# The second norm's scaling on ScalarE, one root and one shift for both norms of a step, fewer routing passes

**Trace summary.** One profiled execution on the slowest core, in us unless ns is written; L12 is line 12 of the kernel. 1 busy time (PEld: TensorE's weight loads), 2 busy tenths in 40 slices (PEclk: granted clock), 3 DMA queues, 4 the chain that ended last, 5 costly groups with the idle time before them and its releaser, 6 DMA issues.

```text
span 381.2 us, 7552 instructions
## 1 busy us (share of the span) xinstructions
PE 314.6 (83%) x1765; PEld 244.4 (64%) x1766; DVE 263.3 (69%) x760; ACT 185.4 (49%) x361; POOL 155.8 (41%) x186
## 2 busy tenths in 40 slices
PE   2838677688697776989999869999999999789960
PEld 2414335344363464868888768898888888678850
DVE  3687997998999878766665526566566665277752
ACT  4457798889975645253333313333333334435530
POOL 2082001157757677555675313333333333413440
PEclk9987998698866769999999969999999999989995
DMA  7699106071193142121222431111111111574513
GB/s 242 186 251 389 53 0 111 0 138 50 37 179 104 49 92 65 43 57 56 65 78 70 107 124 42 42 44 53 42 48 49 42 49 50 149 224 119 150 41 110
DMA packets 28905, 36.22 MB, mean 95 GB/s; under 512 B 4765, under 2 KB 21569, under 8 KB 28496
## 3 DMA queue, kind: packets, MB, share of 16 engines
q1 hardware_dynamic: 21712, 18.67, 18.6%
q0 software_dynamic: 6624, 16.86, 16.1%
q10 hardware_dynamic: 544, 0.39, 0.3%
HBM read 24.27 MB, written 12.09 MB: 95 GB/s over the span
## 4 chain that ended last, share of the span: by engine, by line
PE 49%; DVE 17%; issue 10%; ACT 10%; DMA 6%; SPq 3%; POOL 3%; DVEq 0%; ACTq 0%; POOLq 0%
PE bank L701 14%; PE bank L684 7%; PE bank L686 6%; PE bank L685 6%; PE bank L693 6%; DMA hrow<-choice_rows 2%; DMA choice_rows<-arena,X 2%; POOL choice_rows L477 2%; DVE bn L995 2%; PE bank L635 2%; DVE pmax L1070 2%; DVE arena L1087 1%; PE bank L610 1%; PE bank L594 1%; DMA X<-expert_rows 1%
## 5 line engine op out<-in xcount | busy, mean ns | idle before, releaser
L477 POOL DMA_INDIRECT choice_rows<-arena,X x71 | 69.9, 985 | 126.8 <-ACT arena L939 112.3
L701 PE MATMUL bank<-w,arena 128*128 x568 | 77.2, 280 | 1.8 <-DVE xTl L1330 1.0
L939 ACT ACTIVATE arena<-bank,X 128x128 f32<-128x128 f32 x71 | 26.1, 367 | 100.8 <-PE bank L701 100.8
L701 PEld LDWEIGHTS bank<-w,arena 128*128 128x128 f32 x568 | 70.7, 196 | 3.1 <-issue 3.0
L1328 DVE CAST xTh<-bank 128x128 fp32r<-128x128 f32 x71 | 20.6, 291 | 73.2 <-PE bank L635 72.1
L684 PE MATMUL bank<-w13h,xTh 128*128 x142 | 62.9, 443 | 5.6 <-DVE xTl L1330 5.6
L686 PE MATMUL bank<-w13h,xTl 128*128 x142 | 56.6, 398 | 0.0
L685 PE MATMUL bank<-w,xTh 128*128 x142 | 56.6, 398 | 0.0
L929 ACT ACTIVATE arena<-bank 128x512 f32<-128x512 f32 x71 | 42.3, 598 | 28.6 <-PE bank L686 28.5
L1337 DVE TENSOR_TENSOR arena<-arena,bank 128x512 f32<-128x512 f32 x71 | 48.1, 677 | 2.8 <-ACT arena L929 2.5
L693 PE MATMUL bank<-ident,arena 128*128 128x128 f32 x284 | 43.7, 277 | 1.8 <-DVE arena L1343 1.6
(11 more groups left out here) (181 smaller groups left out, 461.2 us busy)
## 6 DMA issues: line engine op xcount, KB each, us to landing
X<-expert_rows SPq DMA_DIRECT2D x71, 65.0 KB, 1.9
w13h<-in_w POOLq DMA_DIRECT2D x8, 512.0 KB, 8.2
w<-in_w POOLq DMA_DIRECT2D x8, 512.0 KB, 8.0
hrow<-choice_rows SPq DMA_DIRECT2D x7, 512.0 KB, 5.9
w<-in_w SPq DMA_DIRECT2D x1, 2048.0 KB, 12.0
out<-xs SPq DMA_DIRECT2D x7, 256.0 KB, 4.6
choice_rows<-arena,X POOLq DMA_INDIRECT x71, 2.4
expert_rows<-padrow SPq DMA_DIRECT2D x16, 65.0 KB, 4.2
```

Source lines behind the costliest of these rows:

```text
L477: pool.indirect_dma_start(y_d, bass.IndirectOffsetOnAxis(ap=X[b][:, C:C + 1].bitcast(U32), axis=0), yy[b][:], None, bounds_check=2 * TOKEN ...
L701: m = pe.matmul(pY, hhT[b % 2][:, k * P:(k + 1) * P], w2[:, bass.ds(off + k * P, P)], start=k == 0, stop=k == FB - 1)
```

**Starting point.**

- median of 3 runs: 381.51 us (381.5 to 384.74)
- the profiled execution's own time: 382.99 us
- its span: 381.2 us
- PE busy: 314.6 us (83%)
- DVE busy: 263.3 us (69%)
- ACT busy: 185.4 us (49%)
- POOL busy: 155.8 us (41%)
- chain that ended last: PE 49%, DVE 17%, issue 10%, ACT 10%, DMA 6%

**Task.**

```python
h = _layernorm(x) * (1 + ca) + sa                       # norm 1
# attention: mix with the previous token, k, v, sigmoid(r), then a scan over the tokens:
def step(carry, kv):
    q2 = jnp.maximum(p + w, k_t)
    f1 = jnp.exp(p + w - q2)
    f2 = jnp.exp(k_t - q2)
    return ((f1 * a + f2 * v_t, f1 * b + f2, q2), y)
x = x + ga * attn(h)
h = _layernorm(x) * (1 + cb) + sb                       # norm 2
m, sel = jax.lax.top_k(h @ gate_w.T, 2)                 # 2 of 8 experts
m1 = m[:, :1]                                           # and so again for the second choice
factor1 = jnp.maximum(jnp.abs(logits), m1)
mask1 = (m1 - logits) / factor1 > 0.02
p1 = jax.nn.softmax(jnp.where(mask1, -jnp.inf, logits), axis=-1)
for e in range(E):
    out = out + wte[:, e:e + 1] * ((silu(h @ w1[e].T) * (h @ w3[e].T)) @ w2[e].T)
x = x + gb * out

def _layernorm(x, axis=-1, eps=1e-05):
    return (x - m) / jnp.sqrt(v + eps)                  # mean and variance of 128 channels
```

**Change tried.** DVE's norm2 is gone. ACT scales each tile of the second norm straight from pAttn by a scale and a bias, as it does for the first norm, and copies pAttn to xs (x1) behind that. The variances of both norms of a step stand side by side, so that one Ln and one Exp on ACT, and one shift (-mean * rstd) on DVE, serve both; the shift stands between DVE's two scans of the step. Behind the last step ACT does the root, the load of the Silu table, the four scalings and the copy, in that order. In routing, the comparison with the best is done as a difference (at least 0) that is also the softmax's argument, and max(|logit|, best) is taken as max(-logit, best), in one pass for each choice; a round has 13 stages where it had 14.

```diff
@@ -141,14 +141,11 @@
 
         xs = sb("xs", [P, TOKENS // P, C])
         bn1 = sb("bn1", [P, TILES, 6])
-        mv1 = sb("mv1", [P, TILES, 2])
-        lnv1 = sb("lnv1", [P, TILES])
-        rstd1 = sb("rstd1", [P, TILES])
-        shift1 = sb("shift1", [P, TILES])
         bn2 = sb("bn2", [P, TILES, 6])
-        mv2 = sb("mv2", [P, TILES, 2])
-        lnv2 = sb("lnv2", [P, TILES])
-        rstd2 = sb("rstd2", [P, TILES])
+        mv = sb("mv", [P, 2, TILES, 2])
+        lnv = sb("lnv", [P, 2, TILES])
+        rstd = sb("rstd", [P, 2, TILES])
+        shift = sb("shift", [P, 2, TILES])
         xn = sb("xn", [P, TILES, C])
         xn2 = sb("xn2", [P, TILES, C])
         hT = sb("hT", [P, 2, SEQS, T + 1])
...
@@ -171,13 +168,11 @@
 
         LL = sb("LL", [P, 2, PAIRT, E])
         top = sb("top", [P, 2, PAIRT])
-        eq = sb("eq", [P, 2, PAIRT, E])
         pick = sb("pick", [P, 2, PAIRT, E])
         pbest = sb("pbest", [P, 2, PAIRT])
         hot = sb("hot", [P, 2, PAIRT, E])
         hots = sb("hots", [P, PAIRT, E], BF16)
         dif = sb("dif", [P, 2, PAIRT, E])
-        mag = sb("mag", [P, 2, PAIRT, E])
         lim = sb("lim", [P, 2, PAIRT, E])
         keep = sb("keep", [P, 2, PAIRT, E])
         dexp = sb("dexp", [P, 2, PAIRT, E])
...
@@ -251,6 +246,7 @@
             eng.sem_inc(S(f"settled_{eng.engine.name}"), 1)
 
         RANK_AT, PLAN_AT = 5, 7
+        STAGES, DIF_STAGE = 13, 8
 
         block = ctx.enter_context(nc.Block())
 
...
@@ -777,27 +773,33 @@
             act.activation(edecay[:], par[:, 0:1], ACT.Exp).then_inc(S("edecay_ready"), 1)
             act.wait_ge(S("eps_ready"), 1)
 
-            def inv_std(c, mv, lnv, rstd, moments, logged, ready):
-                act.wait_ge(S(moments), c + 1)
-                act.activation(lnv[:], mv[:, :, 1], ACT.Ln, bias=eps[:, 0:1]).then_inc(S(logged), 1)
-                act.wait_ge(S(logged), c + 1)
-                act.activation(rstd[:], lnv[:], ACT.Exp, scale=-0.5).then_inc(S(ready), 1)
-
-            def std1(c):
-                inv_std(c, mv1, lnv1, rstd1, "moments1_ready", "lnv1_ready", "rstd1_ready")
-
-            def std2(c):
-                inv_std(c, mv2, lnv2, rstd2, "moments2_ready", "lnv2_ready", "rstd2_ready")
-
-            def norm(c, dst, rstd, shift, ready):
+            def inv_std(done, c1, c2):
+
+                which = slice(0 if c1 is not None else 1, 2 if c2 is not None else 1)
+                if c1 is not None:
+                    act.wait_ge(S("moments1_ready"), c1 + 1)
+                if c2 is not None:
+                    act.wait_ge(S("moments2_ready"), c2 + 1)
+                act.activation(lnv[:, which, :], mv[:, which, :, 1], ACT.Ln, bias=eps[:, 0:1]).then_inc(S("lnv_ready"), 1)
+                act.wait_ge(S("lnv_ready"), done)
+                act.activation(rstd[:, which, :], lnv[:, which, :], ACT.Exp, scale=-0.5).then_inc(S("rstd_ready"), 1)
+
+            def norm(c, which, rows, dst, known, ready):
+
+                act.wait_ge(S("shift_ready"), known)
                 for k in range(TILES):
-                    m = act.activation(dst[:, k, :], xs[:, bass.ds(c * TILES + k, 1), :], ACT.Identity,
-                                       scale=rstd[:, k:k + 1], bias=shift[:, k:k + 1])
+                    m = act.activation(dst[:, k, :], rows(k), ACT.Identity,
+                                       scale=rstd[:, which, k:k + 1], bias=shift[:, which, k:k + 1])
                 m.then_inc(S(ready), 1)
 
-            def norm1(c):
-                act.wait_ge(S("shift1_ready"), c + 1)
-                norm(c, xn, rstd1, shift1, "xn_ready")
+            def norm1(c, known):
+                norm(c, 0, lambda k: xs[:, bass.ds(c * TILES + k, 1), :], xn, known, "xn_ready")
+
+            def norm2(c, known):
+                norm(c, 1, lambda k: pAttn[:, k * P:(k + 1) * P], xn2, known, "xn2_ready")
+
+            def take_x1(c):
+                act.activation(xs[:, bass.ds(c * TILES, TILES), :], til(pAttn[:]), ACT.Copy).then_inc(S("x1_ready"), 1)
 
             def factors(c, buf, n):
 
...
@@ -837,17 +839,15 @@
             def step(c, odd=False):
                 is0, has1, has2, has = step_kind(c)
                 buf = par_of(c, odd)
-                if has2:
-                    std1(c + 2)
-                if not is0:
-                    act.wait_ge(S("moments2_ready"), c)
-                    act.activation(xs[:, bass.ds((c - 1) * TILES, TILES), :], til(pAttn[:]), ACT.Copy)\
-                        .then_inc(S("x1_ready"), 1)
-                    std2(c - 1)
+                if has2 or not is0:
+                    inv_std(c + 3, c + 2 if has2 else None, None if is0 else c - 1)
                 if has:
                     factors(c, buf, 1)
+                if not is0:
+                    norm2(c - 1, c + 3)
+                    take_x1(c - 1)
                 if has2:
-                    norm1(c + 2)
+                    norm1(c + 2, c + 3)
                 if has:
                     act.wait_ge(S("r_ready"), c + 1)
                     act.activation(rabs[:], pR[:], ACT.Abs).then_inc(S("rabs_ready"), 1)
...
@@ -888,26 +888,26 @@
                         .then_inc(S("negated"), 1)
 
             def likely(r):
-                act.wait_ge(S("dif_ready"), r + 1)
+                act.wait_ge(S("route_step"), r * STAGES + DIF_STAGE)
                 w = window(r)
                 act.activation(dexp[:, :, w, :], dif[:, :, w, :], ACT.Exp).then_inc(S("dexp_ready"), 1)
 
             step.engine = act
-            std1(0)
-            norm1(0)
+            inv_std(1, 0, None)
+            norm1(0, 1)
             act.wait_ge(S("mods_fixed"), 1)
             modulate1(0, 0, first=True)
-            std1(1)
-            norm1(1)
+            inv_std(2, 1, None)
+            norm1(1, 2)
             act.wait_ge(S("edges_ready"), 1)
             factors(0, 0, 0)
             modulate1(1, 1, first=True)
             front(step)
             likely(ROUNDS - 2)
-            act.wait_ge(S("stats2"), NCH)
-            act.activation(xs[:, (NCH - 1) * TILES:, :], til(pAttn[:]), ACT.Copy).then_inc(S("x1_ready"), 1)
-            std2(NCH - 1)
+            inv_std(NCH + 3, None, NCH - 1)
             act.preload_act_table(ACT.Silu)
+            norm2(NCH - 1, NCH + 3)
+            take_x1(NCH - 1)
 
             def rows_last():
 
...
@@ -999,34 +999,25 @@
                 dve.wait_ge(S(told), c + 1)
                 settle(dve)
                 for k in range(TILES):
-                    m = dve.bn_aggr(mv[:, k, :], bn[:, k, :])
+                    m = dve.bn_aggr(mv[:, which, k, :], bn[:, k, :])
                 m.then_inc(S(ready), 1)
 
             def stats1(c):
-                stats(c, lambda k: xs[:, bass.ds(c * TILES + k, 1), :], bn1, mv1, "stats1", "moments1_ready")
+                stats(c, 0, lambda k: xs[:, bass.ds(c * TILES + k, 1), :], bn1, "stats1", "moments1_ready")
 
             def stats2(c, go):
-                stats(c, lambda k: pAttn[:, k * P:(k + 1) * P], bn2, mv2, "stats2", "moments2_ready", go)
-
-            def shift(c, sh, mv, rstd, known, ready):
-                dve.wait_ge(S(known), c + 1)
-                dve.scalar_tensor_tensor(sh[:], mv[:, :, 0], -1.0, rstd[:], ALU.mult, ALU.mult)\
-                    .then_inc(S(ready), 1)
-
-            def shift1_(c, first=False):
-                if not first:
-                    dve.wait_ge(S("xn_ready"), c)
-                shift(c, shift1, mv1, rstd1, "rstd1_ready", "shift1_ready")
-
-            def norm2(c, go):
-
-                dve.wait_ge(S("rstd2_ready"), c + 1)
-                for t in range(TILES):
-                    m = dve.tensor_scalar(xn2[:, t, :], xs[:, bass.ds(c * TILES + t, 1), :], mv2[:, t, 0:1],
-                                          rstd2[:, t:t + 1], ALU.subtract, ALU.mult)
-                    if t == TILES // 2:
-                        go()
-                m.then_inc(S("xn2_ready"), 1)
+                stats(c, 1, lambda k: pAttn[:, k * P:(k + 1) * P], bn2, "stats2", "moments2_ready", go)
+
+            def shifts(known, c1, c2):
+
+                which = slice(0 if c1 is not None else 1, 2 if c2 is not None else 1)
+                dve.wait_ge(S("rstd_ready"), known)
+                if c1 is not None and not (isinstance(c1, int) and c1 == 0):
+                    dve.wait_ge(S("xn_ready"), c1)
+                if c2 is not None and not (isinstance(c2, int) and c2 == 0):
+                    dve.wait_ge(S("xn2_ready"), c2)
+                dve.scalar_tensor_tensor(shift[:, which, :], mv[:, which, :, 0], -1.0, rstd[:, which, :],
+                                         ALU.mult, ALU.mult).then_inc(S("shift_ready"), 1)
 
             dve.wait_ge(S("x_first"), 16)
             stats1(0)
...
@@ -1074,7 +1065,7 @@
 
                 dve.tensor_tensor(seq2(z[:]), seq2(pK[:]), pmax[:, :, 0:T], ALU.subtract).then_inc(S("z_ready"), 1)
 
-            def states(c, buf, go):
+            def states(c, buf, go, norms):
```

(44 more changed lines are left out.)

**Estimate beforehand.** No engine alone was taken to bound the front's steps, and PE to bound the untouched experts. Steps 2 and 4 (+2.2), the two last steps (-1.0) and the handover (+0.7) gave +1.9 us: 383.4 us, range 377.0 to 388.0.

**After the run.** The kernel now needs 1.5% more time.

The kernel before took 381.5 us (median of 4 runs, 379.44 to 384.74), the changed kernel 386.42 us (median of 4, 384.83 to 388.14). The ratio is 1.0153 with a 95% interval of 1.0105 to 1.0201: slower by 1.5%, with 4.9 us between the medians. A ratio in this document is the recorded one, over fast runs alone, and need not be the quotient of the two medians beside it (here 1.013). The profiled execution took 386.33 us (span 384.6 us), that of before 382.99 us.

A forecast was written before the change was run, and what follows sets the result against it.

The forecast's parts named there:

- Within 1%: Whole kernel: time changes by no more than 1% against the kernel before; chance 0.47.
- slower by over 1%: Whole kernel: time rises by more than 1% against the kernel before; chance 0.31.
- slower end: Whole kernel: rexp late in all seven steps at 1.1 us each, handover paying its full 1.6 us; 390.8 us.
- a late rexp: Seven steps with a second norm: ACT's rexp, for which DVE's denominator waits, comes late; each step pays 1.1 us.
- a handover that pays in full: Handover to the experts: the full 1.6 us of ACT's scaling is lost.
- ACT gains 1.1 us a step net: ACT in the front's steps: scalings add 1.6 us, one Ln/Exp pair saves 0.5 us.
- steps 2 and 4: Steps at 50 and 80 us: chain lies on ACT, +1.1 us each, 2.2 us together.
- Step 3: Step at 65 us: chain is DVE's, its gain used up by the later rexp; 0.
- Step 5: Step at 97 us: chain is DVE's, its gain used up by the later rexp; 0.
- steps 6 and 7: The front's two last steps: no norm1 there, -0.5 us each, -1.0 us together.
- +0.7 us: Handover: 1.6 us of scaling between table load and first silu, with DVE's 1.1 us back; +0.7 us.

**Why the prediction was right in its range and wrong in its steps.**

The prediction gave 383.4 us, 377.0 to 388.0, most likely within 1% of before. Measured: 386.4 us against 381.5, slower by 1.5%. The range held it. "Within 1%" had been given 0.47 and "slower by over 1%" 0.31, and it was the second. Its account of a slower end rested on a late rexp (an exponential on ACT) in every step and on a handover that pays in full. The second came true, the first does not set the steps, so that the range held is in part luck.

**The main cause.** The front has steps 0 to 7, of which 1 to 7 have a second norm and 2 to 5 negations of expert weights on ACT. In each step the four scalings of the second norm now stand on ACT (1.5 us) between the moments (mean and variance) and h2T, the modulated second norm that ACT hands to PE, and PE's logits, transposes and attention stand behind h2T in PE's own order. With the scalings moved back to DVE, and the copy of x1 back in front of the root, the kernel took 377.2 us, 0.9% below the kernel before, and the part from the first second-norm statistics to the first down matmul of the experts took 117.2 us instead of 123.6; of these 6.4 us 5.9 lie in steps 1 to 4 and 1.5 in the way from the last statistics to the experts, while steps 5 to 7 were 1.0 longer. When four scalings whose results nobody reads were added to that kernel at the same place on ACT, this part took 123.4 us again, and the kernel 383.9 us.

**ACT at the limit.** The prediction said that ACT gains 1.1 us a step net: in the windows its busy time rose by 1.46, 0.85, 2.05 and 0.52 us in steps 1 to 4, 1.2 on average. It took ACT's row as what sets steps 2 and 4, at +1.1 us each. The direction was right, and they cost 1.37 and 1.75 us; but the first logits matmul came only 0.37 and 0.64 us later after the statistics there, and the rest was lost behind it.

**The steps left out.** The failed step is the one that followed the chain of waits only where it happened to lie. Step 3 was set to 0, as its chain lay on DVE, and step 1 got no term. They cost 1.34 and 1.33 us, as much as the others, so that 2.7 us were missing from the sum. Step 5 was set to 0 too, and was -0.20. A chain on DVE in the kernel before does not mean that ACT had 1.5 us to spare: the slack of the path beside it has to be read as well.

**Which wait carries the loss.** The prediction named rexp, for which the denominator on DVE waits. It does come late: that wait was 0.6 us in all in the kernel before and 6.8 in the changed one. Moving rexp ahead of the first norm's scaling cut it to 1.6 us and moved none of steps 1 to 4 by more than 0.02 us, though DVE then waited 4.0 us longer for the next piece of ACT's row. Moving the second modulation (which writes h2T) ahead of the negations changed no work and left the wait for rexp at 6.8 us; it shortened steps 2, 3 and 4 by 2.1, 1.0 and 1.1 us, and the kernel took 381.1 us, a ratio of 0.998 to the kernel before. PE had waited 4.0 us for h2T before, waited 11.9 us in the changed kernel and 6.8 in this one.

**The clock, which the sum had no term for.** In steps 1 to 4 the time from the statistics to the first logits matmul grew from 39.8 to 41.6 us, but that from there to the next statistics from 19.9 to 23.9. In step 2 the eight logits matmuls took 1.87 us instead of 1.30, behind 3.57 us without a matmul instead of 2.41; in step 3 the granted clock was 0.71 instead of 0.79, and they took 1.88 instead of 1.41. The levels are 1.2 and 2.4 GHz, and 0.71 is a mean of both. With idle matmuls put into PE's waits the clock of step 3 was 0.90 and the step took 16.69 us instead of 17.39, though its logits began no earlier after the statistics (11.13 us in both). That is 0.70 of the 1.34 us that this step had lost; in the kernel before the same matmuls changed it by 0.02 us. The page "TensorE: Matmul & The Clock Gate" of the Trainium skill, section "What's actually happening", states that the throttled state is the default and activity releases it. The trace of step 3 agrees, by these numbers. Over the four steps the clock seems the smaller part of what the scaling costs: against the kernel with the scaling back on DVE they lost 4.0 us ahead of the first logits matmul, where PE waits for ACT, and 1.9 behind it, where the slow matmuls stand. Nor were the idle matmuls a gain of the same size over the whole: they ran too long in steps 2 and 4, step 5 and the handover grew by 1.0 and 1.2 us, and only 1.6 of the 123.6 us were saved.

**The last steps.** -1.0 us was predicted for steps 6 and 7, from DVE's shorter row; measured -1.94 and -0.10. With the scaling on DVE and the rest of the change kept, step 6 took 14.81 us instead of 16.28. So most of that gain belongs to the shared root, the merged routing and the shift between the scans (and to the clock, 0.88 instead of 0.69 in it), not to the scaling's move; which of them gives it was not tried.

**The handover.** +0.7 us was predicted for the way from the last statistics to the experts, DVE's saving set against ACT's 1.6 us; measured +1.61. The first silu waits for ACT alone and began 1.6 us later after the statistics than in the kernel before, so that the saving on DVE bought nothing. With only the handover put back this part took 9.75 us instead of 11.63.

**The sum.** The terms were 2.2 - 1.0 + 0.7 = +1.9 us; in their places stand 3.1 - 2.0 + 1.6, then 2.7 for steps 1 and 3, and -0.2 for step 5, which is +5.2 us; the untouched ends differ by -1.8 in the two traces.

**What to carry to other kernels.**

Before work is moved to the engine with the lower busy share, look where in that engine's program order it lands, and who stands behind it on a third engine: 1.5 us of ACT work in front of what PE waited for cost 1.2 to 1.9 us in each of steps 1 to 4, although ACT was the less busy engine over the span (49% against DVE's 69%). A change made of several parts is worth taking apart: the shared root, the earlier shift and the merged passes alone gave a ratio of 0.991, where the whole change had 1.015. If the work has to be there, put what the other engine waits for first: one swap of two pieces of ACT's row brought the changed kernel back to the time of the kernel before (a ratio of 0.998, 0.993 to 1.003) without removing anything.

**What the runs showed of the hardware that was not expected.**

- A late input of PE was paid twice: once as waiting, and once as a lower clock behind it. In step 1 PE did not wait for the input of the logits in the kernel before, and stood idle for 1.68 us there in the changed kernel; the granted clock of the step was 0.88 instead of 1.00, and the two matmuls of x into the attention's bank took 1.91 us instead of 1.02. Idle matmuls in these waits brought the clock back to 1.00 and those two to 1.02 us. Which matmuls run slow depends on where the slow stretch falls: in step 3 of the kernel before it covered a projection (2.06 us) and part of the logits (1.41 us), and the matmuls of x behind them were fast (1.02 us); in the changed kernel it went on through the logits (1.88 us) and those of x (1.74 us).
- The steps repeat far better than the kernel. Steps that an experiment left alone agreed within 0.1 us as a rule, but the time up to step 1 was 33.3 to 35.9 us and that behind the handover 222.0 to 226.9 us over ten traces whose kernels hardly differ there. The second of these spreads is as large as the effect under study. The granted clock behind the handover was 0.95 in the two longest of them and 0.97 in the three shortest, but also 0.97 in one of 225.7 us; what makes the spread was not tried. The 2.9 us between the medians of the kernel with the scaling on DVE and of the kernel before hold only 1.2 us from the steps.
- In step 1 of the changed kernel four scalings of 128x128 took 1.48 us from the PSUM bank and 1.65 us from SBUF on ACT, where DVE had needed 1.1 us for its four.
